# Attention over 32 batches: score maxima in two PSUM pairs, one bank for every projection, maxima placed by halves

**Profile.** How to read it: one execution, slowest core, us unless ns; L and a number is a source line. 1 busy time by engine, 2 the same in 40 slices (tenths; PEclk the granted TensorE clock), 3 DMA queues, 4 the chain that set the end, 5 groups by cost and what they waited for, 6 DMA issues and landing times. The chain is left out here.

```text
span 2322.7 us, 42242 instructions
## 1 busy us (share of the span) xinstructions
PE 1981.7 (85%) x13966; PEld 1480.5 (64%) x13966; DVE 1621.4 (70%) x2238; ACT 1157.5 (50%) x2266; POOL 719.4 (31%) x687
## 2 busy tenths in 40 slices
PE   5787878778878787745999999999998799999998
PEld 3444444444444444424777777777776699999997
DVE  4677676677777776727787887878886566666664
ACT  1455554545555454523555555555554455555553
POOL 3233333333333333323333333333331111111111
PEclk8799999999999999967999999999999899999999
DMA  3344444444444444310000000000000322222221
GB/s 74 69 87 87 86 85 81 84 83 88 87 88 88 88 83 81 78 23 25 1 0 0 0 0 0 0 0 0 0 0 0 102 72 78 81 81 75 70 78 59
DMA packets 108691, 125.64 MB, mean 54 GB/s; under 512 B 31216, under 2 KB 73200, under 8 KB 108656
## 3 DMA queue, kind: packets, MB, share of 16 engines
q1 hardware_dynamic: 93296, 102.62, 21.6%
q0 software_dynamic: 15360, 22.58, 3.5%
HBM read 56.41 MB, written 9.44 MB: 28 GB/s over the span
## 5 line engine op out<-in xcount | busy, mean ns | idle before, releaser
L379 DVE TENSOR_REDUCE a_top<-a_s 128x4 f32<-128x1024 f32 x256 | 310.8, 1214 | 232.2 <-PE a_s L600 231.6
L476 ACT ACTIVATE a_e<-a_t 128x512 f32<-128x512 f32 x512 | 277.8, 595 | 268.5 <-PE a_t L614 268.5
L389 DVE SCALAR_TENSOR_TENSOR a_e<-a_e,a_w_t 128x1024 f32<-128x1024 f32 x256 | 365.7, 1439 | 8.4 <-ACT a_e L476 8.4
L596 PE MATMUL a_s<-a_add_m,ident_bf 128*128 128x512 bf16 x512 | 159.0, 393 | 76.6 <-DVE a_top L379 70.5
L1665 ACT ACTIVATE c_hid<-c_pH,c_b 128x256 f32<-128x256 f32 x256 | 107.6, 472 | 187.8 <-PE c_pH L1728 187.3
L1287 PE MATMUL b_pS<-b_gated_t,b_decayed 128*128 128x256 f32 x768 | 190.0, 391 | 0.5
L867 POOL TENSOR_TENSOR b_decayed<-b_table,b_mod_t 128x1024 f32<-128x1024 f32 x64 | 118.7, 1875 | 211.6 <-ACT b_mod_t L1133 211.6
L630 PE MATMUL a_v<-a_e,a_v_pad 128*32 128x256 f32 x2048 | 169.7, 415 | 8.7 <-DVE a_e L389 8.7
L656 PE MATMUL a_bank<-a_att,a_wo 128*128 128x256 f32 x256 | 94.8, 534 | 82.1 <-DVE a_att L402 82.1
L1728 PE MATMUL c_pH<-c_x_hi,c_w_hi 128*128 128x256 f32 x512 | 150.1, 293 | 15.4 <-DVE c_w_lo L1630 15.3
L1287 PEld LDWEIGHTS b_pS<-b_gated_t,b_decayed 128*128 128x128 f32 x768 | 139.6, 191 | 35.4 <-issue 19.8
(11 more groups left out here) (252 smaller groups left out, 5454.3 us busy)
## 6 DMA issues: line engine op xcount, KB each, us to landing
a_st<-a_split SPq DMA_DIRECT2D x768, 64.0 KB, 2.4
a_xs<-in_xT SPq DMA_DIRECT2D x32, 256.0 KB, 4.8
x_all<-in_xT SPq DMA_DIRECT2D x32, 256.0 KB, 3.3
a_r_rep<-a_r_rows POOLq DMA_DIRECT2D x32, 256.0 KB, 5.4
c_we<-in_we SPq DMA_DIRECT2D x32, 256.0 KB, 2.7
c_key_t<-in_keyT SPq DMA_DIRECT2D x32, 256.0 KB, 3.2
c_value<-in_key SPq DMA_DIRECT2D x32, 256.0 KB, 2.7
out<-c_y POOLq DMA_DIRECT2D x32, 256.0 KB, 3.3
```

The source lines that it names most:

```text
L379: dve.tensor_reduce(top[:, qc].rearrange("p (r j c) -> p r j c", r=2, j=4)[:, :, j], ps_s[:], AX.X, ALU.max)\
L389: dve.scalar_tensor_tensor(out=buf[:], in0=buf[:], scalar=BIG, in1=w_t[par][:, kc].unsqueeze(1).to_broadcast([P, 4, S]), op0=ALU.min, op1= ...
L476: act.activation(e[g % E_BUFS][:, 2 * r:2 * r + 2], ps_t[r][:], ACT.Exp).then_inc(exp_done, 1)
L596: pe.matmul(ps_s[:, r], ident_bf[:], add_m[par][:, qc].unsqueeze(1).to_broadcast([P, C, S]), start=True, stop=False)
```

**Timings so far.**

| what | value |
|---|---|
| median of 3 runs | 2332.06 us (2331.54 to 2334.53) |
| profiled execution | 2324.42 us, span 2322.7 us |
| TensorE busy / weight loads | 1981.7 us (85%) / 1480.5 us |
| VectorE busy | 1621.4 us (70%) |
| ScalarE busy | 1157.5 us (50%) |
| GpSimd busy | 719.4 us (31%) |
| granted clock, 400 to 600 us | 0.95 |
| TensorE busy, 400 to 600 us | 162.98 us of 200 |
| VectorE busy, 400 to 600 us | 145.21 us of 200 |
| score maxima (L379) | 256 of 1214 ns; 232.2 us of idle time before them |

**Task.**

```
Q, K, V = proj(Wq, bq), proj(Wk, bk), proj(Wv, bv)      # 16 heads of 16
lam = 10 * exp(-5 * u_prev); use_sparse = lam >= 1
scores = einsum('bhqd,bhkd->bhqk', Q, K) * scale
dense  = softmax(scores + lam * prior_bias) @ V
sparse = softmax over the 32 keys that idx names for each query, @ V
x = x + where(use_sparse, sparse, dense).reshape(B, S, D) @ Wo.T + bo
```

**Patch.** The score maxima get two pairs of PSUM banks used in turn. To pay for them, Q, K, V, the turned maxima and the output projection all share one bank, and both halves of the value product share one bank too. The turned maxima are handled in two halves of eight heads, the first in group 5, the second in group 0 of the next body, and ScalarE itself issues their transfers, right behind its exponentials. The output projection runs two bodies behind instead of one, split over groups 6 and 7, with its tiles doubled. V moves one group earlier, the normalization one group later, GpSimd's work is in another order, and in the setup the one-hot table lies over the `e` buffers. The core of the diff:

```diff
-    e = [sb(f"e{i}", [P, 4, S], F32) for i in range(E_BUFS)]
-    top = sb("top", [P, C, HEADS], F32)
-    max_row = sb("max_row", [HEADS, S], F32R)
-    raw_v = [sb(f"raw{half}", [P, C, S], F32) for half in range(2)]
+    e_all = sb("e", [P, E_BUFS, 4, S], F32)
+    e = [e_all[:, i] for i in range(E_BUFS)]
+    top = sb("top", [P, C, 2, HEADS // 2], F32)
+    max_row = [sb(f"max_row{half}", [HEADS // 2, S], F32R) for half in range(2)]
...
-    att = sb("att", [P, C, S], F32)
+    att = [sb(f"att{i}", [P, C, S], F32) for i in range(2)]
...
-    hot = sb("hot", [P, K_SPARSE, S], BF16)
+    hot = e_all[:].bitcast(BF16).rearrange("p i a (b s) -> p (i a b) s", s=S)
...
-    ps_s = ps("s", [P, 2, C, S])
+    ps_s = [ps(f"s{i}", [P, 2, C, S]) for i in range(2)]
     ps_t = [ps(f"t{r}", [P, C, S]) for r in range(2)]
-    ps_v = [ps(f"v{half}", [P, C, S]) for half in range(2)]
-    bank0 = ps("bank0", [P, C, S])
-    bank1 = ps("bank1", [P, C, S])
-
-    d_const, d_idx, d_u, d_mask, d_w, d_b = (sem(n) for n in ("d_const", "d_idx", "d_u", "d_mask", "d_w", "d_b"))
...
-        body(1, 1, True, True, True)
-        if NB > 4:
-            with pairs(eng, 2, NB - 2) as n:
+        for n in range(1, 4):
+            body(n, n % 2, True, True, True)
+        if NB > 6:
...
-        def maxima(n, par):
-
-            sp.wait_ge(mrow_done, n + 1)
-            for r in range(2):
-                sp.dma_start(st[par][64 * r + 48:64 * r + 49, 0].bitcast(F32), max_row[8 * r:8 * r + 8].bitcast(F32))\
-                  .then_inc(d_max, 16)
-
...
             if finish:
-                denominators(n - 1)
+                denominators(n - 1, 1 - par)
+            if proj:
+                masks(n + 2, par)
+            if finish:
+                compact(n - 1)
+            if not (isinstance(n, int) and n < 3):
+                residual(n - 3)
             if maxi:
                 weights(n + 1, 1 - par)
-            if not (isinstance(n, int) and n < 2):
-                residual(n - 2)
             if finish:
-                compact(n - 1)
+                reciprocal_rows(n - 1)
             if proj:
                 low_parts(n + 2, par)
             if finish:
-                reciprocal_rows(n - 1)
                 spread(n - 1)
-            if proj:
-                masks(n + 2, par)
+                merge(n - 1, 1 - par)
 
         low_parts(0, 0)
...
             half, cc, j, qc = members(g)
-            if g == 0:
-                at_least(dve, mt_done, n)
+            if g % 4 == 0:
+                at_least(dve, mt_done[half], n)
             dve.wait_ge(s_done, n * GROUPS + g + 1)
-            dve.tensor_reduce(top[:, qc].rearrange("p (r j c) -> p r j c", r=2, j=4)[:, :, j], ps_s[:], AX.X, ALU.max)\
+            dve.tensor_reduce(top[:, qc, half].rearrange("p (r j c) -> p r j c", r=2, j=2)[:, :, cc], ps_s[g % 2][:], AX.X, ALU.max)\
                .then_inc(red_done, 1)
...
-        def normalize(n):
+        def normalize(n, par):
             dve.wait_ge(d_rep, 16 * (n + 1))
             dve.wait_ge(d_merge, 64 * (n + 1))
-            at_least(dve, wo_done, n)
-            dve.tensor_tensor(att[:], raw_v[0][:], r_rep[:], ALU.mult).then_inc(att_done, 1)
+            if not (isinstance(n, int) and n < 2):
+                dve.wait_ge(wo_done, n - 1)
+            dve.tensor_tensor(att[par][:], raw_v[par][0][:], r_rep[:], ALU.mult).then_inc(att_done, 1)
...
-                if g == 3 and finish:
+                if g == 2 and finish:
                     reciprocal(n - 1)
-                if g == 6 and finish:
-                    normalize(n - 1)
+                if g == 7 and finish:
+                    normalize(n - 1, 1 - par)
...
-        def max_rows(n):
-            act.wait_ge(mt_done, n + 1)
+        def max_rows(n, par, half):
+
+            act.wait_ge(mt_done[half], n + 1)
             if not (isinstance(n, int) and n == 0):
-                act.wait_ge(d_max, 32 * n)
-            act.activation(max_row[:], bank1[0:HEADS, 0], ACT.Copy).then_inc(mrow_done, 1)
-
-        def raw(n, half):
+                act.wait_ge(d_max[half], 32 * n)
+            act.activation(max_row[half][:], bank[0:HEADS // 2, 0], ACT.Copy).then_inc(mrow_done[half], 1)
+
+        def place_max(n, par, half):
+
+            act.wait_ge(mrow_done[half], n + 1)
+            for r in range(2):
+                act.dma_start(st[par][64 * r + 48:64 * r + 49, 0, 2 * half:2 * half + 2].bitcast(F32),
+                              max_row[half][4 * r:4 * r + 4].bitcast(F32)).then_inc(d_max[half], 16)
+
+        def raw(n, par, half):
 
             act.wait_ge(pv_done, n * GROUPS + 4 * (half + 1))
-            at_least(act, att_done, n)
-            act.activation(raw_v[half][:], ps_v[half][:], ACT.Copy).then_inc(raw_done, 1)
+            if not (isinstance(n, int) and n < 2):
+                act.wait_ge(att_done, n - 1)
...
         def body(n, par, proj, maxi, finish):
             for g in range(GROUPS):
+                if g == 0:
+                    max_rows(n, par, 1)
+                if g == 5 and maxi:
+                    max_rows(n + 1, 1 - par, 0)
                 exps(n, g)
+                if g == 0:
+                    place_max(n, par, 1)
+                if g == 5 and maxi:
+                    place_max(n + 1, 1 - par, 0)
                 if g == 0 and maxi:
                     weight_parts(n + 1, 1 - par)
                 if proj:
@@ -506,15 +520,13 @@
                         whole_k(n + 2)
                     elif g == 2:
                         high_parts(n + 2, par)
-                if g == 6 and maxi:
+                if g == 4 and maxi:
                     values(n + 1, 1 - par)
-                if g == 6:
-                    raw(n, 0)
-                if g == 7 and finish:
-                    projected(n - 1)
-            if maxi:
-                max_rows(n + 1)
-            raw(n, 1)
+                if g == 5:
+                    raw(n, par, 0)
+                if g == 7 and not (isinstance(n, int) and n < 2):
+                    projected(n - 2)
+            raw(n, par, 1)
 
         act.wait_ge(lam_done, 1)
...
         def project_q(n, par):
             pe.wait_ge(d_xs[par], landed(n, par))
-            if isinstance(n, int) and n < 4:
-                if n == 2:
-                    pe.wait_ge(qf_done, C * 2)
-                else:
-                    at_least(pe, v_done, (0, 1, 1, 2)[n])
+            if isinstance(n, int) and n < 2:
+                at_least(pe, v_done, n)
             else:
-                pe.wait_ge(delta_done, n - 3)
+                pe.wait_ge(mrow_done[1], n - 1)
             for m in range(C):
                 for k in range(C):
-                    ins = pe.matmul(bank0[:, m], wq[:, k, m * P:m * P + P], xs[par][:, k], start=(k == 0), stop=(k == C - 1))
...
         def project_k(n, par):
-            if isinstance(n, int) and n == 1:
-                pe.wait_ge(kf_done, 1)
-            elif not (isinstance(n, int) and n == 0):
-                pe.wait_ge(mrow_done, n - 1)
+            pe.wait_ge(qf_done, C * (n + 1))
             for m in range(C):
...
         def project_v(n, par, m):
 
             if m == 0:
                 if isinstance(n, int) and n == NB - 1:
-                    pe.wait_ge(delta_done, n - 2)
+                    pe.wait_ge(mrow_done[1], n)
                 else:
-                    pe.wait_ge(qf_done, C * (1 if isinstance(n, int) and n == 0 else n + 2))
+                    pe.wait_ge(kf_done, 1 if isinstance(n, int) and n == 0 else n + 2)
...
-            if not (isinstance(n, int) and n == 0 and g == 0):
-                pe.wait_ge(red_done, n * GROUPS + g)
+            if not (isinstance(n, int) and n == 0 and g < 2):
+                pe.wait_ge(red_done, n * GROUPS + g - 1)
             for r in range(2):
-                pe.matmul(ps_s[:, r], ident_bf[:], add_m[par][:, qc].unsqueeze(1).to_broadcast([P, C, S]), start=True, stop=False)
...
-            if g == 0:
-                pe.wait_ge(d_max, 32 * (n + 1))
+            if g % 4 == 0:
+                pe.wait_ge(d_max[half], 32 * (n + 1))
...
             pe.wait_ge(p_done, n * GROUPS + g + 1)
             if g == 0:
                 pe.wait_ge(v_done, n + 1)
-                if not (isinstance(n, int) and n == 0):
-                    pe.wait_ge(raw_done, 2 * n - 1)
+                at_least(pe, raw_done, 2 * n)
             if g == 4:
-                at_least(pe, raw_done, 2 * n)
+                pe.wait_ge(raw_done, 2 * n + 1)
             for j in range(4):
-                ins = pe.matmul(ps_v[half][32 * j:32 * j + 32, cc], v_pad[par][:, kc, 4 * (2 * cc + half) + j], e[g % E_BUFS][:, j],
+                ins = pe.matmul(ps_v[32 * j:32 * j + 32, cc], v_pad[par][:, kc, 4 * (2 * cc + half) + j], e[g % E_BUFS][:, j],
...
-        def transpose_max(n):
-            pe.wait_ge(red_done, (n + 1) * GROUPS)
-            if isinstance(n, int) and n == NB - 1:
-                pe.wait_ge(mrow_done, n)
```

(137 more changed lines are left out.)

26 lines of the change are left out of this document (12 added, 14 removed).

**Estimate beforehand.** Bound by the order in which TensorE and VectorE hand one pair of score banks back and forth; 5.5 - 0.6 - 2.0 - 0.8 = 2.1 us a batch, times 31 is 65; 2332 - 65 + 3, about 2270 us, range 2215 to 2310.

**Effect.** New time over old: 0.9626, so faster.

The changed kernel takes 2245.6 us (median of 4 runs, 2243.77 to 2249.04) beside 2333.3 us of the kernel before in the same session. The ratio is 0.9626, 95% interval 0.9609 to 0.9643: 87.7 us or 3.7% less. The prediction said 2270 us.

The account below looks back on a forecast made before the run.

Parts of the forecast that it names:

- 2.1 us less a batch: Attention batch: what is left of 5.5 us of removed waits after 0.6, 2.0 and 0.8 us are added back.
- Three waits of TensorE, 5.5 us a batch: Attention: waits for maxima (2.0 us), normalized values ahead of the output projection (2.3) and transferred maxima (1.2) are removed.
- The maxima are turned twice, 0.6 us more: Attention, TensorE: turning the maxima twice adds 0.6 us a batch.
- ScalarE pays 1.44 us for each pair of transfers: Attention, between exponentials: issues by ScalarE, if they cost what SyncE's do, take 1.44 us a pair, 2.9 a batch.
- K waits 2.0 us for Q's eviction: Group 0, one bank: Q's eviction stands behind exponentials, issues and weight parts, an estimated 2.0 us of new TensorE wait.
- 0.8 us for the drain at the end of a body and GpSimd's passes: Body's end: last weighing drains before the next scores, and GpSimd's passes lengthen VectorE's, about 0.8 us a batch.
- 3 us given back in the tail: Tail of the attention: two output projections there give 3 us back.
- The way to slower: Single bank strictly alternates TensorE and ScalarE, five evictions a batch at 1.0 us each: 2363 us; chance of slower 0.06.
- The maxima by halves: Attention: TensorE's wait for the transferred maxima, 1.2 us a batch, is removed.

**Why the prediction was right in sign and size, and where it was not.**

**The main cause.** The change removes waits of TensorE, and with them most of the time that the engine spent at half clock. From 200 to 800 us that time went from 61 to 17 us. Between the 2nd and the 29th normalization a batch went from 29.96 to 27.73 us, 2.2 us less; batches without any time at half clock took 28.6 us before and 27.3 after, so some 1.2 us of this are the waits alone and the other 1.0 us, an estimate from these means, is that only 4 batches of 27 still hold time at half clock, where 21 did.

The gain needs two parts of the change together: the output projection a batch later, and the second pair of score banks. With the projection put back one batch behind, and all else of the change kept, the kernel took 2322.3 us, ratio 0.9974: only 0.3% of the 3.7% is left. With a single pair of score banks and all else kept it took 2301.8 us, ratio 0.9880: 1.2% is left. The two losses, 81 and 59 us on the scale of the 2333.3 us kernel, add up to more than the 88 us that the change won, so the parts do not add. What makes the difference is TensorE's clock. With the earlier projection every batch counted but one holds time at half clock, with the single pair 12 of 27. Matmuls of constants were then put into the wait ahead of the earlier projection, and, in the kernel with a single pair, into the two waits at the end of a body. The first kernel, with GpSimd's old order, took 2271.8 instead of 2320.0 us and the second 2267.3 instead of 2301.8, both at a granted clock of 1.00 from 200 to 800 us. So at full clock the earlier projection costs 32 us and the single pair 27 us, 11 of them ahead of the first normalization, and the rest of their price, some 49 and 32 us, is the clock. These are estimates: the changed kernel itself is at 0.99, and the filling could cost something of its own.

What the runs do not show: neither part was tried by itself on the old kernel, and the transfers issued by ScalarE, the move of V and the earlier factor in the setup were not undone. Nor is it shown why a single pair, which adds waits of 0.50 us, makes the clock fall behind a lull of 0.58 and 1.10 us that the changed kernel has too.

**The time of a batch: right in size, by terms that cancelled.** The forecast was 2.1 us less a batch; the mean went from 29.96 to 27.73 us, 2.2 less, and 64.7 us were won between the first and the last normalization where 65 was said.

- *Three waits of TensorE, 5.5 us a batch, go away, all on the path.* They went: the waits for the maxima, for the normalized values and for the transferred maxima are gone from the trace. But a little more than half of it came back ahead of the value product, as the fifth point shows.
- *The maxima are turned twice, 0.6 us more.* Too high: a turn of eight heads takes 0.38 us where one of sixteen took 0.60, so two take 0.2 us more.
- *ScalarE pays 1.44 us for each pair of transfers, 2.9 us a batch.* Too high, and it was part of the next estimate. The timeline after shows the queue busy for 1.18 us and the engine idle for 0.42 us:

```profile
506.26 0.59 ACTq L486 DMA_DIRECT2D a_st<-a_max_row  x1
...
506.88 0.59 ACTq L486 DMA_DIRECT2D a_st<-a_max_row  x1
507.65 0.81 ACT L500 ACTIVATE a_dense_w<-a_off_t,a_mix 128x512 f32<-128x512 f32 x1 [0.42 <-issue]
```

  The issues run beside exponentials that were already queued. The Trainium skill (DMA: Bandwidth & Descriptors, Issuing engines are not separate DMA queues) has it that starting transfers from several engines saves only the issuing sequencer's time, usually small beside the transfer. In this trace that time is 0.59 us of the queue for each issue, and 0.42 us of idle ScalarE for two.
- *K waits 2.0 us for Q's eviction.* Four times too high: 0.46 us. About 1 us of the difference is the issue price, 1.44 reckoned against 0.42.

```profile
509.85 1.99 PE L565 MATMUL a_bank<-a_xs,a_wk 128*128 128x256 f32 x8 [0.46 <-ACT a_full L434]
```

- *0.8 us for the drain at the end of a body and GpSimd's passes.* A quarter of what it is. From 400 to 800 us TensorE waits 45.5 us for the weighing, some 3.2 us a batch, where it waited 3.3 us, some 0.2 a batch, before. At the end of a body that is 0.58 and 1.10 us:

```profile
501.88 0.64 PE L637 MATMUL a_v<-a_e,a_v_pad 128*32 128x256 f32 x8 [0.58 <-DVE a_e L386]
503.62 0.64 PE L637 MATMUL a_v<-a_e,a_v_pad 128*32 128x256 f32 x8 [1.10 <-DVE a_e L386]
```

  In the middle it is GpSimd:

```profile
516.37 3.67 DVE L386 SCALAR_TENSOR_TENSOR a_e<-a_e,a_w_t 128x1024 f32<-128x1024 f32 x1
...
516.57 2.38 POOL L244 TENSOR_TENSOR a_split<-a_full,a_split 128x1024 fp32r<-128x1024 f32 x1
...
520.09 0.64 PE L637 MATMUL a_v<-a_e,a_v_pad 128*32 128x256 f32 x8 [1.47 <-DVE a_e L386]
```

  The weighing lasts 3.67 us, about its usual 1.21 plus GpSimd's 2.38. The Trainium skill (SBUF — State Buffer, Who interferes with whom) says that a VectorE instruction with two SBUF inputs contends with a GpSimd instruction that reads SBUF, and that the shared ports are an exclusive lock. The trace agrees: the weighing, recorded 0.20 us ahead of GpSimd's pass, is longer by about the whole of it. And with that pass computed for 32 of 256 columns (1.40 us instead of 2.37) the weighings took 1267 ns on average instead of 1678; the kernel then took 2235.6 us, ratio 0.9597, no clear gain, at a clock of 0.93.
- *The clock was not in the sum.* The granted clock rose from 0.95 to 0.99 between 200 and 800 us. Of these 600 us, 61 stood at half clock before and 17 after, and from the first normalization to the last 114 and 63. The 50 us less are worth some 25 us of work at full speed, an estimate that takes TensorE as busy in all of them. Filling only the old kernel's wait ahead of the projection raised its clock to 0.97 and won 9 us, since the clock then fell behind the wait for the transferred maxima instead; what the old kernel would take at full clock was not measured.

**The start: missed.** The sum had 3 us given back in the tail and nothing for the start. The tail costs nothing, and 14.1 us were won ahead of the first normalization. In the first batch the eight score groups have nothing to overlap with, and a group went from 3.09 to 1.69 us with two pairs. With the single pair back, the first normalization came at 121.5 us, against 108.9. Another 5.1 us come, by the trace, from a line of the setup: the factor `lam`, scaled ahead of the one-hot table, lets ScalarE evict the first Q projection at 16.6 instead of 25.8 us, and the first scores start at 38.6 instead of 43.7 us. No run put that line back. The two come to more than 14.1 us because the normalization also moved one group later.

**The way to slower** that the prediction feared was the single bank as a strict alternation of TensorE and ScalarE, with five evictions a batch at 1.0 us each. TensorE's waits for evictions into that bank are 0.46 us a batch for K and 0.1 us for Q; none other shows.

**The maxima by halves** were reckoned as 1.2 us a batch. With both halves turned and sent at the end of the body the kernel took 2237.0 us, ratio 0.9611, the same within the intervals. The wait for the transfer came back at some 0.5 us a batch, and the value product waited some 1.0 us a batch less. So the halves do remove a part of this wait, but nothing is won by it.

The time came out 24 us below the forecast of 2270 us: the batches gave the 65 us that were said, the start and the tail 17.8 us more than was said, and most of the rest is that the two medians lie 87.7 us apart and the two traced executions, from which these parts are read, 79.5.

**What to carry to other kernels.**

Look at the clock ahead of and behind every wait of TensorE: where the same matmuls show two durations, one twice the other, the wait costs itself and a part again. Filling the wait with useless matmuls is a cheap test that parts the two, if all such waits are filled: with one filled, the fall can move to the next. Two changes that each remove a wait may be worth little apart and much together: with either one undone, 0.3% or 1.2% were left here of 3.7%. So neither should be judged by one run alone. And read the unloaded start of a kernel for itself, since a chain that the steady state half hides stands there at its full length.

**What the runs showed of the hardware that was not expected.**

- Whether the clock falls is not settled by one wait: with a single pair of score banks the same waits of 0.58 and 1.10 us were followed by Q projections of 3.78 us in one batch and 1.97 us in the next. Why one body falls and its neighbour does not stays open.
- A fall that is filled away can come back at the next wait. In the old kernel the clock fell 15 times from 200 to 800 us, always at the projection's wait of 2.1 to 2.7 us; with that wait filled it fell ten times behind the wait of 1.1 to 1.4 us for the transferred maxima, where it had not fallen before.
- Useless matmuls made the kernel with the earlier projection 48 us faster (2320.0 to 2271.8 us), at a granted clock of 1.00 instead of 0.90.
- Less work on GpSimd, the low parts for 32 of 256 columns only, went with a lower granted clock of TensorE, 0.93 against 0.99. Batches without time at half clock took 26.2 us instead of 27.3, but 17 of 27 held such time instead of 4, and nothing was won that can be measured.
- A transfer issued by ScalarE costs the engine far less than its queue shows: 0.33 and 0.42 us idle for two issues of 0.59 us each, in two batches.
